# Cross-attention and mixture-of-experts block on one core: row maxima twelve slots ahead of the scores, other slots for users of the shared bank, another prologue

### What is the reference?

```python
# x: (8, 256, 128) float32, ctx: (8, 512, 128) float32, mask: (8, 256, 512) bool
q = split_heads(layernorm(x) @ W_Q.T); k = split_heads(ctx @ W_K.T); v = split_heads(ctx @ W_V.T)
scores = where(mask, -inf, einsum('bhqd,bhkd->bhqk', q, k) / sqrt(8))
att = softmax(scores); att = where(isnan(att), 0, att)
x = x + tanh(g_xattn) * (merge_heads(einsum('bhqk,bhkd->bhqd', att, v)) @ W_O.T)
xn = layernorm(x)
p = softmax(xn @ Wg); top_p, top_i = top_k(p, 2)
# for each of the two chosen experts e of a row:
#   y += top_p[e] * (relu(xn @ W1[e] + b1[e]) @ W2[e] + b2[e])
x = x + tanh(g_ffn) * y
```

### What was edited?

- The maxima lead the scores by 12 slots: units 0 to 11 of batch `a` stand in slots 4 to 15 of one step, units 12 to 15 in slots 0 to 3 of the next. The negated maxima of the first half are transposed in slot 12 (before: 9), copied in slot 13 (9), those of the second half transposed in slot 4 (0) and copied in slot 5 (0).
- Users of `misc` move: the V projection from slot 7 to 13, the K projection from 5 to 6, the second transpose of heads from 4 to 5, the transpose of the normed rows from 6 to 7.
- From the second batch on, ScalarE copies the projected Q and K once in float32, and GpSimd makes all three parts; VectorE no longer computes a rest.
- In the prologue only batch 0 is projected before the flag and the branch. Batch 1 is projected in the same step as the maxima of batch 0, which rotate over three PSUM tiles for their first 12 units. Loads are put in another order and over two queues, the Q stack of batch 0 goes through the ScalarE queue, the mask is reduced in two halves, the ones of the stack are set before all else, and the products that only keep PE going are bf16 ones of 512 columns; those of the first four slots of scores are gone.

```diff
+SPLITS = 4
+ROTATED = 12
...
-K_SLOT = 5
+K_SLOT = 6
+LAG = 4
...
+def max_unit(a, b, slot):
+
+    if slot < LAG:
+        return b, UNITS - LAG + slot
+    return a, slot - LAG
+
+
+def maxima_over(a, b, slot):
+
+    return not a and (not b or slot >= LAG)
+
...
 
 
-def first_steps(step, between=None):
+def first_step(step):
 
     step(Batch(0, 0), None, None, None, None)
-    if between:
-        between()
...
-    step(None, Batch(0, 0), None, None, None)
+    step(Batch(0, 1), Batch(0, 0), None, None, None)
     for s in (0, 1):
...
+        def max_bank(a, v, spare):
+
+            if a.first and v < ROTATED:
+                return (mx_bank, ffn_bank, st_bank)[v % 3]
+            return ffn_bank if spare and v % 2 else mx_bank
+
+        q_job = (q_parts, q_scratch, q_stack, Q_RUNS, q1_ready, q_split, q_scratch_out)
+        k_job = (k_parts, k_scratch, k_stack, K_RUNS, k1_ready, k_split, k_scratch_out)
+
+        def write_parts(queue, p, parts, scratch, _, runs, high, split, written):
+
+            if p.first:
+                hold(queue, high, 1)
+            hold(queue, split, count(p, SPLITS, SPLITS))
+            if not p.early:
+                hold(queue, stack_in[p.par][1], 16 * STACK_DMAS * p.turn)
+            t0 = 0
+            for part, n, copies in runs:
+                src = parts[:, part:part + n, :]
+                if copies > 1:
+                    src = src.to_broadcast([P, copies, parts.shape[2]])
+                t1 = t0 + n * copies
+                dst = scratch[p.par, t0:t1].rearrange("t j d i n -> (j d i) t n")
+                queue.dma_start(dst, src).then_inc(written, 16)
+                t0 = t1
+
+        def read_stack(queue, p, half, _, scratch, rows, runs, high, split, written):
+
+            hold(queue, written, count(p, 16 * SCRATCH_DMAS, 16 * SCRATCH_DMAS))
+            pairs = slice(half * HALF, (half + 1) * HALF)
+            for j in range(2):
+                queue.dma_start(rows[p.par][64 * j:64 * j + QK_ROWS, pairs, :], scratch[p.par, :, j, :, pairs, :]
+                                ).then_inc(stack_in[p.par][half], 16)
+
...
-            sp.dma_start(mask_all[:, :, :], mask_tiles).then_inc(mask_in, 16)
+            load_ctx(Batch(0, 0))
+            half_tiles = B * QT // 2
+            for h in range(2):
+                tiles = slice(h * half_tiles, (h + 1) * half_tiles)
+                sp.dma_start(mask_all[:, tiles, :], mask_tiles[:, tiles, :]).then_inc(mask_in[h], 16)
+            sp.dma_start(x_all[:, QT:2 * QT, :], x_tiles[:, QT:2 * QT, :]).then_inc(x_second_in, 16)
             load_ctx(Batch(0, 1))
-            sp.dma_start(x_all[:, QT:2 * QT, :], x_tiles[:, QT:2 * QT, :]).then_inc(x_second_in, 16)
             load_mask(Batch(0, 0))
             sp.dma_start(wv_sb[:, :], wvT).then_inc(wv_in, 16)
             load_mask(Batch(0, 1))
...
-                    hold(sp, high, count(p, 1, 1))
-                    hold(sp, low, count(p, 2, 2))
-                    if not p.early:
...
+                    write_parts(sp, p, *q_job)
+                write_parts(sp, p, *k_job)
...
             def step(p, a, b, c, d):
-                if p and not p.early:
-                    load_ctx(p)
-                if b:
-                    max_rows(b, 1)
                 if a and not a.first:
                     read_stacks(a, 1)
                 if p and not p.early:
+                    load_ctx(p)
                     load_mask(p)
+                if b:
+                    max_rows(b, 1)
+                if b and b.first:
+                    for dst, src in ((wo_sb[:, :], woT), (wg_sb[:, :], wg), (w1_sb[:, :, :], w1),
+                                     (b1_sb[:, :, :], b1), (w2_sb[:, :, :, :], w2), (b2_sb[:, :], b2)):
+                        sp.dma_start(dst, src).then_inc(ffn_in, 16)
+                if a and a.first:
+                    max_rows(a, 0)
                 if p:
                     write_scratch(p)
                     read_stacks(p, 0)
                 if p and p.first:
                     read_stacks(p, 1)
-                if a:
+                if a and not a.first:
                     max_rows(a, 0)
-                if a and a.first:
-                    for dst, src in ((wo_sb[:, :], woT), (wg_sb[:, :], wg), (w1_sb[:, :, :], w1),
-                                     (b1_sb[:, :, :], b1), (w2_sb[:, :, :, :], w2), (b2_sb[:, :], b2)):
-                        sp.dma_start(dst, src).then_inc(ffn_in, 16)
                 if d:
                     store(d)
 
-            first_steps(step)
+            first_step(step)
+            for half in range(2):
+                hold(sp, stack_in[0][half], 16 * STACK_DMAS)
             sp.dma_start(x_all[:, 2 * QT:, :], x_tiles[:, 2 * QT:, :]).then_inc(x_rest_in, 16)
...
+            gp.memset(warm[:, :], 1.0).then_inc(warm_set, 1)
...
-                    hold(gp, written, count(a, 16 * SCRATCH_DMAS, 0))
-                gp.tensor_scalar(parts[:, 1, :], rest[:, :], 1.0, 1.0, ALU.mult, ALU.mult).then_inc(low_ready, 1)
-                gp.wait_ge(low_ready, count(a, 2, 1))
-                gp.tensor_tensor(parts[:, 2, :], rest[:, :], parts[:, 1, :], ALU.subtract).then_inc(low_ready, 1)
+            def split_rest(a, parts, rest, taken, split):
+
+                gp.wait_ge(taken, 1)
+                gp.tensor_scalar(parts[:, 1, :], rest[:, :], 1.0, 1.0, ALU.mult, ALU.mult).then_inc(split, 1)
+                gp.wait_ge(split, 1)
+                gp.tensor_tensor(parts[:, 2, :], rest[:, :], parts[:, 1, :], ALU.subtract).then_inc(split, SPLITS - 1)
+
+            def split_full(a, parts, full, rest, taken, split, written):
+
+                hold(gp, taken, count(a, 1, 1))
+                hold(gp, written, count(a, 16 * SCRATCH_DMAS, 0))
+                gp.tensor_scalar(parts[:, 0, :], full[:, :], 1.0, 1.0, ALU.mult, ALU.mult).then_inc(split, 1)
+                hold(gp, split, count(a, SPLITS, 1))
+                gp.tensor_tensor(rest[:, :], full[:, :], parts[:, 0, :], ALU.subtract).then_inc(split, 1)
+                hold(gp, split, count(a, SPLITS, 2))
+                gp.tensor_scalar(parts[:, 1, :], rest[:, :], 1.0, 1.0, ALU.mult, ALU.mult).then_inc(split, 1)
+                hold(gp, split, count(a, SPLITS, 3))
+                gp.tensor_tensor(parts[:, 2, :], rest[:, :], parts[:, 1, :], ALU.subtract).then_inc(split, 1)
 
...
-                    gp.wait_ge(xn_ready, 1)
-                    set_ones(0)
+                if a and a.first:
+                    set_ones(1)
+                    constants()
                 if a:
                     mask_bias(a)
-                if p and p.early:
-                    low_parts(p, k_parts, k_rest, k_rest_ready, k_low_ready, k_scratch_out)
-                if p:
-                    low_parts(p, q_parts, q_rest, q_rest_ready, q_low_ready, q_scratch_out)
+                if a and a.first:
+                    fill_values()
+                if p and p.first:
+                    split_rest(p, k_parts, k_rest, k_taken, k_split)
+                    split_rest(p, q_parts, q_rest, q_taken, q_split)
+                elif p:
+                    split_full(p, q_parts, q_full, q_rest, q_taken, q_split, q_scratch_out)
                 if c:
                     rstd(c, ln2_step, rstd2, rstd2_ready)
-                if p and not p.early:
-                    low_parts(p, k_parts, k_rest, k_rest_ready, k_low_ready, k_scratch_out)
-
-            first_steps(step)
-            set_ones(1)
-            constants()
-            fill_values()
+                if p and not p.first:
+                    split_full(p, k_parts, k_full, k_rest, k_taken, k_split, k_scratch_out)
+
+            set_ones(0)
+            first_step(step)
             later_steps(gp, step)
 
 
...
+            def project_k(p, b, c):
                 pe.wait_ge(ctx_in[p.par], 16 * (p.turn + 1))
-                if p.early:
-                    if p.first:
-                        pe.wait_ge(wk_in, 16)
-                    else:
-                        pe.wait_ge(k_rest_ready, 1)
+                if p.first:
+                    pe.wait_ge(wk_in, 16)
                     bank_x = st_bank[:, 0, :]
                 else:
-                    pe.wait_ge(q_rest_ready, count(p, 1, 1))
                     if c:
                         pe.wait_ge(att_n_ready, count(c, 2, 2))
+                    elif b:
+                        pe.wait_ge(neg_maxT_ready, count(b, 2, 2))
+                    else:
+                        pe.wait_ge(q_taken, count(p, 1, 1))
                     bank_x = misc[:, :]
                 pe.matmul(bank_x, wk_sb[:, :], ctx_sb[p.par][:, :], start=True, stop=True).then_inc(k_mm, 1)
 
-            def project_v(a, p, c):
+            def project_v(a):
                 if a.first:
                     pe.wait_ge(wv_in, 16)
-                if c:
-                    pe.wait_ge(att_nT_ready, count(c, 1, 1))
-                elif p:
```

(206 more changed lines are left out.)

56 lines of the change are left out of this document (24 added, 32 removed).

### What does the profiler show before the change?

One profiled execution on the slowest core, in us unless ns is written; L12 is line 12 of the kernel. 1 busy time (PEld: TensorE's weight loads), 2 busy tenths in 40 slices (PEclk: granted clock), 3 DMA queues, 4 the chain that ended last, 5 costly groups with the idle time before them and its releaser, 6 DMA issues.

```text
span 402.9 us, 8704 instructions
## 1 busy us (share of the span) xinstructions
PE 368.1 (91%) x2981; PEld 211.2 (52%) x2981; DVE 270.9 (67%) x651; ACT 222.2 (55%) x474; POOL 50.5 (13%) x69
## 2 busy tenths in 40 slices
PE   3479999899999999999979999999999999999785
PEld 1135543344455555565545555565556555557775
DVE  2468958978787688768677778668776862332443
ACT  2100257665757665666636666666666667773432
POOL 4460111112011101102011201101100000000000
PEclk9999999999999999999989999999999999999999
DMA  7555633130413041303212041304010000000000
GB/s 225 181 188 133 246 105 129 46 113 2 139 30 113 2 137 44 113 2 116 65 42 72 0 137 42 111 0 134 19 61 2 2 16 3 0 15 2 0 15 14
DMA packets 26774, 28.35 MB, mean 70 GB/s; under 512 B 2472, under 2 KB 21808, under 8 KB 26480
## 3 DMA queue, kind: packets, MB, share of 16 engines
q1 hardware_dynamic: 26448, 27.55, 21.9%
q10 hardware_dynamic: 288, 0.33, 0.3%
HBM read 17.25 MB, written 10.62 MB: 69 GB/s over the span
## 4 chain that ended last, share of the span: by engine, by line
PE 67%; DVE 19%; issue 7%; DMA 3%; ACT 2%; POOL 1%; SPq 1%; DVEq 1%; ACTq 0%; POOLq 0%
PE bank L616 13%; PE ffn_bank L720 9%; PE ffn_bank L702 8%; DVE row_max L937 7%; PE st_bank L594 7%; PE mx_bank L551 6%; PE mx_bank L702 5%; PE bank L561 4%; DVE acc L1044 3%; PE st_bank L720 2%; PE bank L526 2%; PE ffn_bank L551 2%; PE bank L639 2%; PE bank L516 1%; DVE xn L923 1%
## 5 line engine op out<-in xcount | busy, mean ns | idle before, releaser
L821 ACT ACTIVATE probs<-st_bank 128x512 f32<-128x512 f32 x256 | 139.2, 599 | 55.2 <-PE st_bank L594 55.1
L937 DVE TENSOR_REDUCE row_max<-mx_bank 128x2 f32<-128x1024 f32 x107 | 130.6, 1221 | 26.1 <-PE mx_bank L551 24.5
L616 PE MATMUL bank<-probs,v_sb 128*32 128x256 f32 x1024 | 82.2, 393 | 0.3 <-ACT att_sb L828 0.3
L720 PEld LDWEIGHTS ffn_bank<-w_sb,h_sb 128*128 128x128 f32 x400 | 48.4, 191 | 23.6 <-issue 13.6
L720 PE MATMUL ffn_bank<-w_sb,h_sb 128*128 128x128 f32 x400 | 57.5, 287 | 2.5 <-DVE acc L1044 2.2
L859 ACT ACTIVATE h_sb<-ffn_bank,b_sb 128x256 f32<-128x256 f32 x86 | 36.0, 470 | 35.2 <-PE ffn_bank L702 35.2
L551 PE MATMUL mx_bank<-k_stack,q_stack 48*128 48x512 bf16 x214 | 44.0, 406 | 12.1 <-DVE row_max L937 6.5
L594 PE MATMUL st_bank<-q_stack,k_stack 50*128 50x256 bf16 x512 | 53.6, 281 | 1.1 <-ACT probs L821 0.7
L702 PE MATMUL ffn_bank<-xn2T,w_sb 128*128 128x256 f32 x172 | 49.6, 411 | 0.0
L447 POOL TENSOR_TENSOR rstd<-var_eps,minus_half 128x2 f32<-128x2 f32 x16 | 11.2, 700 | 256.7 <-DVE var_eps L916 242.5
L702 PEld LDWEIGHTS ffn_bank<-xn2T,w_sb 128*128 128x128 f32 x172 | 29.6, 192 | 20.1 <-issue 17.7
(11 more groups left out here) (95 smaller groups left out, 338.3 us busy)
## 6 DMA issues: line engine op xcount, KB each, us to landing
k_stack<-k_scratch SPq DMA_DIRECT2D x32, 192.0 KB
k_scratch<-k_parts SPq DMA_DIRECT2D x8, 384.0 KB, 2.5
q_stack<-q_scratch SPq DMA_DIRECT2D x32, 96.0 KB
k_scratch<-k_parts SPq DMA_DIRECT2D x8, 256.0 KB, 2.9
w_sb<-in_w SPq DMA_DIRECT2D x2, 1024.0 KB
ctx_sb<-in_ctxT SPq DMA_DIRECT2D x7, 256.0 KB, 2.7
q_scratch<-q_parts SPq DMA_DIRECT2D x8, 192.0 KB, 2.3
mask_sb<-in_mask SPq DMA_DIRECT2D x8, 128.0 KB, 4.8
```

The lines of the kernel that those rows point to most:

```text
L616: mm = pe.matmul(av_bank[VW * jj:VW * (jj + 1), (g % 2) * S:(g % 2 + 1) * S], v_sb[b.par][:, ch, 4 * g + jj, :], probs[:, g % 2, unit, jj ...
L720: mm = pe.matmul(target[:, k * P:(k + 1) * P], h_sb[:, x_ % 4, ch, t * P:(t + 1) * P], w2_sb[:, x_, ch, :], start=(ch == 0), stop=(ch == H ...
L821: act.activation(probs[:, g % 2, u % 4, j, :], st_bank[:, j, :], ACT.Exp, scale=SCALE).then_inc(probs_ready, 1)
L937: dve.tensor_reduce(row_max[:, qt, :, i], source[:, :, :], AX_X, ALU.max).then_inc(mx_read, 1)
```

### How long did it take before?

| | before |
|---|---|
| median of 3 runs | 402.75 us |
| lowest, highest | 400.04, 404.49 us |
| profiled execution, its own time | 404.73 us |
| its span in the profile | 402.9 us |
| PE busy | 368.1 us (91%) |
| DVE busy | 270.9 us (67%) |
| ACT busy | 222.2 us (55%) |
| POOL busy | 50.5 us (13%) |
| chain that ended last | PE 67%, DVE 19%, issue 7%, DMA 3% |
| mean granted PE clock | 0.995 |

### What happened to the run time?

Run time went up by 1.4%.

The changed kernel took 411.25 us (median of 5 runs, 409.43 to 415.80) against 403.97 us for the kernel before (5 runs, 400.04 to 405.92). The ratio is 1.0145, with a 95% interval of 1.010 to 1.019: slower by 1.0 to 1.9%. The prediction was 388 us, with 380 to 397 as its range.

The account below looks back on a forecast made before the run. It took the prologue's PE waits (first stack, then maxima) and the 16-slot steps, paced by PE, then by the PE and DVE chain, as the limits: 402.75 - 9 - 5.5 = about 388 us, range 380 to 397.

Parts of the forecast that it names:

- the stack of batch 1: Prologue, slot 4: this stack queues behind the negated maxima's trip, costing 3 to 4 us, about what dropped filler products return.
- The strongest way to end slower: Late first-half trips 10.5 us, batch 1's stack 5 us, misc users 3.5 us: 407 us; chance of any slower result 0.04.
- Prologue, forecast minus 9 us: Before the first scores: earlier maxima and quicker reductions let scores start 9 us earlier than 45.33 us.
- The first maxima were to start near 18 us: Prologue: ones off the chain, Q and K on two queues, earlier PE branch; maxima near 18 us instead of 22.99.
- Twelve maxima were to take 15 us: Prologue: three rotating tiles let DVE run at 1.225 us per reduction, so twelve take about 15 us.
- the forecast of 36 us: Prologue: start of scores at about 36 us, with the trip of the negated maxima exposed.
- Steps, forecast minus 5.5 us: 16-slot steps: V projection moved and DVE freed of both rests; seven steps give 5 to 6 us.
- The V projection was to fill time: Steps: its 0.89 us of PE leaves the PE-limited first half for slot 13, where PE waits for reductions.
- the forecast 0.7 to 0.9: Gain in us for each of seven 16-slot steps, from the moved V projection and DVE losing both rests.
- The end, forecast unchanged: End of the kernel: it keeps its tail, with no term in the sum.

### Why was the prediction wrong?

**Main cause.** The changed kernel is slower because of the order of one DMA queue in the first step with scores. The changed program puts the 2 MB of expert weights between the maxima trip of batch 0 and the stack write of batch 2. That write then lands in 6.5 us (2.7 in the kernel before), and the negated maxima of batch 1, queued behind it, arrive at 81.3 us; in the kernel before, the scores of batch 1 started at 75.1 us. PE idles for 8.3 us, and its clock drops to 1.2 GHz for 17 us (74.4 to 91.4 us of the span). With only the weight loads moved behind the trip, the kernel took 404.5 us, and the ratio to before fell from 1.0145 to 1.0052. With the transfers left late and PE merely kept busy by 38 filler products through the wait, it took 405.9 us (1.0061). So the clock that falls with the wait is a large part of the loss: from the scores of batch 1 to those of batch 2 the kernel took 37.8 us before, 41.7 changed and 36.3 with the wait filled. With the filler products as in the kernel before it took 414.2 us (1.0295), so the new fillers are not the cause.

**Where the 10 us went.** The two profiled executions differ by 10.0 us of span (402.9 and 412.9). Up to the scores of batch 0 the changed one is 1.3 us ahead. It loses 7.5 us from there to the scores of batch 1 and 3.9 us on to those of batch 2, gains 3.2 us up to those of batch 7, and loses 3.1 us behind them.

**The missing term.** The diff shows the weight loads in a new place; the prediction's sum had no term for what they would delay. It looked for the cost at the stack of batch 1 (3 to 4 us, balanced by dropped fillers). The stretch from the scores of batch 0 to those of batch 1 was thus to be no longer than before; it grew from 29.9 to 37.4 us. The strongest way to end slower named late trips in each of seven steps, beside a late stack and a longer chain of users of `misc`. PE waited 3.1 us in all for trips after 100 us, and with the trip put ahead of the stack reads not at all, so the shorter lead is not the cause. It does keep the kernel from gaining: with the weights moved back PE reached the scores of batch 1 at 70.9 us and waited 3.7 us for a trip that went out as early as in the kernel before.

**Prologue, forecast minus 9 us.** Measured minus 1.3 us, and minus 1.7 to 2.4 in three experiments that leave the prologue alone. The first maxima were to start near 18 us and started at 25.7, when the Q stack of batch 0, sent through the ScalarE queue, had landed (last read issued at 16.97, 8.71 us to landing). With it on the SP queue again, K and Q half by half, the maxima started at 22.1 us and the scores 2.7 to 3.8 us earlier, but no gain in the total could be measured. The Trainium skill, page "DMA: Bandwidth & Descriptors", section "Queues, rings and completion order", says that the SP and ScalarE queues use the same 16 DMA engines and are not engines of their own; the trace fits that, in that a second queue here brought no earlier landing. Twelve maxima were to take 15 us and took 18.3: the K and V projections now stand among them and took 2.00 and 2.05 us at the lower clock, more than twice the 0.86 and 0.89 us of later steps, and VectorE idled 1.2 and 1.6 us behind them. The trip of the negated maxima, for which the forecast of 36 us left about 3 us, was not waited for.

**Warm-up products.** The new ones did raise the clock (the Q projection took 0.70 us instead of 1.22), but PE then waited for the stack and the clock was back at 1.2 GHz from about 13 to 54 us. The kernel before ran its first 57 us at the lower level too, by the durations of its products.

**Steps, forecast minus 5.5 us.** The V projection was to fill time in which PE waits for reductions; this was read from 12.4 us of waits of PE's weight loads. Those overlap products and are not idle PE. PE products waited only 6.2 us in the kernel before from 160 to 320 us, 2.75 us of it in one place, so moving 0.89 us of PE work had little to fill. Three of the four steps from batch 3 to batch 7 took 125.5 us before and 125.2 after. With the weights moved back, with the wait filled and with the trip put first the same three took 124.3 us each time: 0.4 us a step, half of the forecast 0.7 to 0.9. Which part of the change gives it was not tested. The fourth holds the loop's jump on VectorE: 47.1 us before, 42.3 after. There VectorE ran nothing for 3.4 us in the kernel before, PE waited 2.75 us for a maximum and its clock fell for 3.4 us; in the changed kernel the jump (2.9 us) fell where PE had other work. That gain of 4.8 us was not foreseen and is not shown to come from the V projection: it is luck that the changed kernel did not end slower still. With the trip put first, that step took 48.5 us, with a wait of 4.2 us for a maximum, so it depends on where the jump falls.

**The end, forecast unchanged.** From the scores of batch 7 to the end the kernel before took 74.6 us, the changed one 77.7, and 76.0 to 77.2 in four of the experiments. The last four maxima of batch 7 now stand in the first slots of its scores, where the kernel before had none: all scores of that batch took 33.7 us instead of 32.6. The first half alone grew by 0.9 us, which is four times the 0.22 us of a unit's maxima products at full clock. The rest goes with more time at the lower clock.

**What stays open.** With the weights moved back the kernel is still 0.5% (0.1 to 0.9%) slower than before, though it reaches the scores of batch 1 at 74.6 us. Its profile shows 10 us at the lower clock with a wait of 3.7 us, the longer end, and a context load for batch 2 that goes out at about 50 us instead of 43, for which PE waited 0.5 us. Which of these account for it is not shown; they were not undone together in one run.

### What carries over to other kernels?

When a schedule is made tighter, follow each DMA queue in program order and ask for every bulk load which small latency-bound transfer stands behind it; here 2 MB of loads ahead of an 8 KB round trip cost more than all the slots saved. Price a wait of TensorE with the slower clock that goes with it: here waits of 3 to 9 us in the first steps came with 10 to 27 us at half clock, and waits of 2.8 and 4.2 us in the middle of the kernel with 3.4 and 6.8 us. Count a gain from moved TensorE work only against waits of the products, not of the weight loads.

### What did the runs show of the hardware?

- After the wait of 8.3 us the granted clock stayed at 1.2 GHz for 10 us of renewed work, with four score products taking 0.54 us instead of 0.32. With only the weight loads put late in the kernel before, 24 us passed at the lower level, with PE busy for 22.8 us of them, behind a wait of 3.0 us. The Trainium skill, page "TensorE: Matmul & The Clock Gate", section "Part 1: The HAM clock gate", gives the same two levels and an idle engine as the reason to fall; the traces agree on both.
- The granted clock of the kernel before is shown as 1.00 for its first 57 us, while the four score products at 45.33 us took 0.54 us and the same products later 0.32 us. The record starts late; mean clocks of 0.995 and 0.912 can't be compared.
- The 8 KB trip into DRAM took 4.5 us behind stack reads on its queue and 1.35 us ahead of them.
